# The last group of an attention stage: its normalisation ahead of the group before's logits, its sums stored ahead of its own logits

### What does this kernel compute?

```python
h = _layernorm(x) * (1 + ca) + sa
x = x + ga * attn(h)                    # B, N, D = 4, 2048, 256; H = 16 heads
h = _layernorm(x) * (1 + cb) + sb       # the router's and the experts' input
# _L0_ffn_ref(h):
logits = xf @ Wr.T                      # T = 8192 tokens, E = 48 experts
vals, idx = jax.lax.top_k(logits.T, cap)    # cap = int(1.5 * T / E) = 256
w = jax.nn.softmax(vals, axis=-1)
xg = xf[idx]
...                                     # two matmuls for each expert, scatter-add
x = x + gb * out
...                                     # second layer: state-space convolution, channel mix
```

### Which lines change?

The router steps of the last group (15) are put in as soon as part 5 of group 14 is in the list, so that they alternate with the parts that are left of group 14 (6 and 7): 15's part 0, 14's part 6, 15's part 1, 14's part 7, then the rest of 15. And the last group's sums (`x_again`, to `acc`) are stored after the issue of its rows and ahead of the wait for its logits, not behind the logits' store.

```diff
             if t - 3 >= b * TB and (t - 3) % G == G - 1:
-                run(side)
-                side = steps("router", (t - 3) // G, 8)
+                if (t - 3) // G == NG - 1:
+                    while ("router", 5, NG - 2) not in order:
+                        next(side)
+                    unfinished.append(steps("router", NG - 1, 8))
+                else:
+                    run(side)
+                    side = steps("router", (t - 3) // G, 8)
         unfinished.append(side)
...
                 elif (name, part) == ("router", 6):
                     sp.wait_ge(h2_mod, i + 1)
                     sp.dma_start(hrow_t[:, i * G:i * G + G, 0:D], h2[:, :, :]).then_inc(st_h2, 16)
+                    if i == NG - 1:
+                        first_sums(i)
                 elif (name, part) == ("router", 7):
                     sp.wait_ge(lg_ready, i + 1)
                     sp.dma_start(logits_dram[:, i * 512:i * 512 + 512], lg[:, :]).then_inc(st_lg, 16)
-                    if i == NG - 1:
-                        first_sums(i)
```

### Where does the old version spend its time?

The page is one execution under the profiler, slowest core; times in us unless marked ns, Lnnn a source line. Parts: engine busy times, 40 slices in busy tenths (PEclk is TensorE's granted clock), DMA queues, the critical chain, the costliest instruction groups (busy, mean ns, idle before and its releaser), DMA issues. The chain is left out here.

```text
span 2110.3 us, 31083 instructions
## 1 busy us (share of the span) xinstructions
PE 1750.0 (83%) x11293; PEld 1334.0 (63%) x11293; DVE 1415.6 (67%) x3357; ACT 824.5 (39%) x1525; POOL 828.7 (39%) x871
## 2 busy tenths in 40 slices
PE   7888998899979996983348999999999730997998
PEld 4456776577657774761236777777887500885776
DVE  4556896689677876673877797978631148447774
ACT  2222443244324431341613444444466344115553
POOL 1210443135422552255011545444588566003544
PEclk8869998899989997895558999999999965998999
DMA  4010111101110111012421656565667560551111
GB/s 143 20 35 8 31 52 45 50 11 63 43 62 11 35 50 42 5 63 74 122 46 52 169 149 170 146 166 138 184 172 184 106 194 9 165 148 36 41 51 60
DMA packets 237635, 176.66 MB, mean 84 GB/s; under 512 B 81213, under 2 KB 231717, under 8 KB 237357
## 3 DMA queue, kind: packets, MB, share of 16 engines
q1 hardware_dynamic: 208968, 145.00, 23.4%
q0 software_dynamic: 18432, 27.54, 6.2%
q10 hardware_dynamic: 10084, 2.15, 0.5%
HBM read 133.39 MB, written 41.26 MB: 83 GB/s over the span
## 5 line engine op out<-in xcount | busy, mean ns | idle before, releaser
L1402 PE MATMUL ps<-late,w 128*128 128x256 f32 x1536 | 363.4, 387 | 2.9 <-ACT late L1561 2.9
L1402 PEld LDWEIGHTS ps<-late,w 128*128 128x128 f32 x1536 | 286.6, 193 | 40.6 <-ACT late L1561 5.3
L1298 POOL DMA_INDIRECT acc<-late,token_index x96 | 164.0, 1709 | 246.2 <-DVE late L1726 224.1
L1561 ACT ACTIVATE late<-ps,b_columns 128x256 f32<-128x256 f32 x384 | 158.8, 471 | 144.9 <-PE ps L1402 144.7
L579 POOL TENSOR_TENSOR numerators<-numerators,eps_kv_sum 128x272 f32<-128x272 f32 x64 | 48.7, 762 | 419.4 <-DVE numerators L1011 418.9
L1289 POOL DMA_INDIRECT gathered<-hrow,token_index x96 | 99.3, 1034 | 129.7 <-DMA token_index<-idx_dram 101.0
L949 DVE TENSOR_REDUCE key_max<-ps 128x8 f32<-128x512 f32 x128 | 82.4, 683 | 91.8 <-PE ps L700 91.5
L1726 DVE TENSOR_SCALAR late<-ps,gathered,inverse_sums 128x256 f32<-128x256 f32 x96 | 47.6, 538 | 129.3 <-PE ps L1426 124.6
L766 PEld LDWEIGHTS ps<-kv_blocks,query_featuresT 128*128 128x128 f32 x1024 | 124.8, 199 | 1.2 <-issue 1.0
L766 PE MATMUL ps<-kv_blocks,query_featuresT 128*128 128x34 f32 x1024 | 125.1, 279 | 0.0
L861 ACT ACTIVATE query_featuresT<-ps 128x512 f32<-128x512 f32 x128 | 75.5, 590 | 82.1 <-PE ps L756 82.1
(11 more groups left out here) (334 smaller groups left out, 4155.8 us busy)
## 6 DMA issues: line engine op xcount, KB each, us to landing
w<-in_L_ffn_W_dram SPq DMA_DIRECT2D x48, 1024.0 KB, 6.2
toeplitz_reversed<-kernel_dram SPq DMA_DIRECT2D x32, 512.0 KB, 4.0
w<-in_L_ffn_W_dram SPq DMA_DIRECT2D x48, 256.0 KB, 6.9
x_tiles<-in_L_attn_query_dram SPq DMA_DIRECT2D x16, 512.0 KB, 4.2
x_again<-in_L_attn_query_dram SPq DMA_DIRECT2D x16, 512.0 KB, 4.1
acc<-x_again SPq DMA_DIRECT2D x16, 512.0 KB, 2.9
hrow<-expert_in SPq DMA_DIRECT2D x16, 512.0 KB, 2.9
x_all<-acc SPq DMA_DIRECT2D x16, 512.0 KB, 8.3
```

Source lines behind the costliest of these rows:

```text
L1298: pool.indirect_dma_start(out=acc, out_offset=bass.IndirectOffsetOnAxis(idx[:, e // EG % 2, e % EG, t:t + 1], 0), in_=y[:, e % 3, t, :], i ...
L1402: m = pe.matmul(ps[HID[n % 3]][:, j % 2 * CAP:(j % 2 + 1) * CAP], w1[:, e % NW, j // 2 * KH + k, j % 2 * P:j % 2 * P + P], xgT[:, e % 2, k ...
L1561: m = act.activation(hT[:, e % 2, i, :], ps[HID[(4 * e + n) % 3]][:, i % 2 * CAP:(i % 2 + 1) * CAP], ACT.Gelu, bias=b1T[:, e * SK + i:e * ...
```

### What were the times without the change?

| | us |
|---|---|
| median of 3 runs (lowest to highest) | 2122.38 (2109.41 to 2125.07) |
| the profiled execution's own time | 2112.81 |
| its span in the profile | 2110.3 |
| store of group 14's rows (`hrow<-expert_in`) issued | 958.23 |
| GpSimd's last modulation of group 14 ends | 958.20 |
| transposes of group 14 (L788) end | 960.96 |
| GpSimd's last scaling of the sums (L603) | 976.74 to 979.10 |

### What was expected?

The prediction took a chain of dependent steps, not any engine's work, to bound the attention's end; 6.7 us plus 1.3 us gave 8.0 us off 2122.4 us, so 2114.4 us, with a range of 2103 to 2121 us.

### Did it help?

The edit saved 0.52% of the run time.

| | kernel before | changed kernel |
|---|---|---|
| median, us (lowest to highest, 20 runs each) | 2118.2 (2108.97 to 2128.94) | 2107.05 (2099.03 to 2115.02) |
| profiled execution: its span, us | 2110.3 | 2100.3 |
| end of group 15's last sums, us from the start | 959.79 | 958.24 |
| issue of the store of group 15's logits | 983.79 | 975.52 |
| first load of the next stage | 988.08 | 978.32 |

The ratio is 0.9948, with a 95% interval of 0.9932 to 0.9964. By the median of before that is 11.0 us less, with an interval of 7.6 to 14.4 us. The forecast was 8.0 us; in the two traces the stretch that the change touches is 8.2 us shorter, 20.08 us in place of 28.29.

What follows compares the result with a forecast made beforehand.

Steps and rivals of the forecast that it cites:

- What bounds the place: End of the attention: a chain of dependent steps for the last four tiles bounds it, while every engine mostly waits.
- The first term: VectorE, end of attention: group 15's statistics start ahead of group 14's logits reduction, moving the whole chain 6.7 us earlier.
- The buffer that group 14's store and transposes still read: Group 15's normalisation writes it near 963.1 us; neither group 14's store nor its transposes, ending at 960.96, hold it.
- The second term: Attention's end: with the sums stored earlier, the logits land last and the next stage's loads come 1.3 us earlier.
- stored during the transposes of group 15: End of attention: the sums' store goes out during the transposes, so that the logits land last.
- The terms add, and are kept: Later stages start behind barriers that move with the attention's end, so 8.0 us is kept to the end.
- The way to the other side: Untouched stages: runs spread over 15.7 us; a later stage at a lower granted clock hides the gain, near 2127 us.

### Why was the prediction right?

**The main cause.** The kernel is faster because VectorE no longer waits for the logits of group 14, the last group but one, before it begins the layer norm's statistics of group 15, the last. With this reordering alone, and the store of the sums where it was, the stretch from the last sums to the next stage's first load went from 28.29 to 21.57 us; with only the wait put back into the changed kernel it went from 20.08 to 26.27 us. The earlier store of the sums is the smaller part, 1.5 us.

**What bounds the place.** It was forecast that a chain of dependent steps bounds the end of the attention, not an engine's work, so that steps started earlier end earlier by as much. The chain from the statistics to the logits' store kept its length: 17.23 us before (966.56 to 983.79), 17.24 us after (958.28 to 975.52). Only its start moved.

**The first term, 6.7 us.** The time from the last sums to the logits' store fell from 24.00 to 17.28 us, by 6.72 us. Of it, 6.2 us were the wait: with the wait put back, and the 0.68 us reduction of group 14's logits still behind the statistics, the stretch to the next stage grew by 6.19 us. The remaining 0.5 us is put down to the reduction, which had stood between the wait and the statistics. The buffer that group 14's store and transposes still read did not get in the way, as forecast: they were done at about 959.6 and 959.43, and the normalisation that writes it started at 961.57. The Trainium skill bears on the cause in "DVE: scalar operands, raw-bit mode, write accounting and state across instructions", section "Flops that outlive an instruction": "The DVE's queue is one in-order queue". The traces agree: in the kernel before, the statistics had their inputs at 959.79 and stood until 966.56 behind an instruction that they do not need.

**The second term, 1.3 us.** It was forecast that the next stage waits for the store that lands last, and that with the sums stored earlier this would be the small store of the logits. That held. In the kernel before, the loads came 0.92 us after the sums had landed (984.16 + 3.0 = 987.16 us), and in the changed one 0.90 us after the logits had (975.52 + 1.9 = 977.42 us). Only the size was a little off: with the store moved alone the loads came 2.80 us after the logits' issue in place of 4.29 us, so the term is 1.49 us. The forecast took 2.9 and 2.0 us, the medians of two stores each; the sums' last store by itself took 3.0 us, and the logits' last store, with no large store issued right behind it, 1.9 us, which gives 984.16 + 3.0 - 983.79 - 1.9 = 1.47 us. The sums were also to be stored during the transposes of group 15. In fact the store was issued at 970.85 us, 0.3 us after those had ended, because GpSimd's scaling of the sums ended at 970.82 us; it landed at about 973.8 us, still ahead of the logits' issue at 975.52 us, so this cost nothing.

The 416 KB by which the two stores differ cost 1.0 us of landing in the changed kernel; at that rate the 96 KB would take an estimated 0.2 us, so most of the small store's 1.9 us does not go by its bytes. The Trainium skill, "DMA: Bandwidth & Descriptors", section "Anatomy of one DMA — SWDGE (gpsimd) path", puts a transfer at about 2.0 us and the bytes over 436 GB/s. That page's fit is for transfers that GpSimd issues; by it the 512 KB would take an estimated 3.2 us and the 96 KB 2.2 us. The stores of this kernel, on the sync engine's queue, took 2.9 to 3.0 us and 1.9 to 2.0 us, some 0.2 to 0.3 us less.

**The terms add, and are kept.** 6.72 + 1.49 = 8.21 us, and the changed kernel shows 28.29 - 20.08 = 8.21 us. The stages behind took 1122.22 us before and 1121.98 us after, so nothing was given back.

**The sum.** 8.0 us was forecast, and with it 2114 us from the median of before known then, 2122.38 us, which came from three runs. Over 20 runs it is 2118.2 us, so the base was 4.2 us too high; that is the larger part of the 7 us by which 2107.05 us lies under the forecast. The measured difference, 11.0 us (7.6 to 14.4), holds the 8.2 us of the traces. Whether the other 2.8 us are real is not settled; no trace shows a place for them: in the five profiled kernels (the one before, the changed one and the three of the experiments) the part behind the logits' loads took 1120.4 to 1122.2 us, and it was not shortest in the changed one. Sorted after the fact, the five lowest of the 20 times have a median of 2109.41 us before and 2101.34 us after, 8.1 us less, and the five highest 2125.07 and 2114.49 us, 10.6 us less. So what goes beyond the 8.2 us is not in the shortest times.

**The way to the other side** that was named, a spread between runs larger than the gain, is real but did not decide: single runs of the changed kernel (up to 2115.02 us) are slower than single runs of before (from 2108.97 us), so two single runs need not have shown the gain, and the medians of 20 do. Nor did a stage behind the change run at a lower clock and hide the gain: the mean granted clock was 0.883 in the profiled execution of before and 0.885 in that of the changed kernel, and the part behind took 1122.22 and 1121.98 us.

### What carries over to other kernels?

Where an engine's list of work goes by a common order of steps, look at the end of a stage, where the last pieces of work run out, for an instruction that waits for another engine's late result while the inputs of the one behind it are ready; the idle time put down to that result, plus the instruction itself, is about what a swap gives (here 6.17 + 0.68 = 6.85 us by the profile, and 6.72 us measured), if the chain behind it has no other wait that then ends last. At a stage's end, issue the large store as soon as its data are there, so that only the small one lands after the last arithmetic. To judge gains of half a per cent or less on a kernel whose runs spread over about 20 us, measure the stretch between two events on either side of the change in each trace; the whole time of a few runs can't tell the terms apart: 12 runs gave 5.7 and 5.5 us for two halves that are 6.7 and 1.5 us in the traces.

### What did the runs show of the hardware that was not expected?

The stretch between two fixed events repeats far better than the whole execution. The 24.00 us from the last sums to the logits' store are the same to 0.01 us in the kernel before and with the store moved alone, and so are the 17.28 us in the changed kernel and in the one with the reordering alone, while the time up to the last sums, where the changes touch nothing, was 959.79 us in the kernel before, 958.24 us in the changed one, 959.62 us with the reordering alone, 965.43 us with the store moved alone and 960.89 us with the wait put back: a range of 7.2 us, nearly the whole gain. Of the 5.6 us by which the kernel with the store moved alone lies over the kernel before, 4.6 us were there by the first sums of the attention (206.9 against 202.3 us). What makes this part vary was not looked into further.

The whole time of one kernel goes with its granted clock. Of the 29 runs of the kernel before, the ten shortest (2108.41 to 2110.90 us) had a mean granted clock of 0.884 to 0.887, and the seven longest (2124.07 to 2126.88 us) one of 0.876 to 0.881. Whether the clock is the cause of the longer times was not tested.
